# Expert rows turned by a transposing DMA, and expert weights loaded from ScalarE's queue

### What is the reference?

```python
x = x + _L0_xattn_ref(_layernorm(x, axis=-1), ctx_1024, ctx_1024, ...)
x = x + _L0_ffn_ref(_layernorm(x, axis=-1), L0_ffn_router_w, L0_ffn_w1, L0_ffn_w2)

def _L0_ffn_ref(x, router_w, w1, w2):
    ...
    h = jax.nn.gelu(jnp.einsum('td,edh->teh', xf, w1), approximate=False)   # d 256, h 1024
    y = jnp.einsum('teh,ehd->ted', h, w2)
    out = jnp.einsum('te,ted->td', cw, y)                                   # cw: two nonzero of 8
```

### Which lines change?

The plain row load becomes a transposing one: `rows_d` is read as fp16 (128 rows of 512) and arrives turned in `xcol[0]`; ScalarE copies it to `xcol[1]`, and VectorE from there to `xT`. TensorE's `turn` and the fp16 identity go. In DRAM the prepared weights lie as [expert, 8 pieces, 128, 1024] instead of [expert, 128, 8192], so that the contiguous pieces are of 2 KB and not of 16 KB; stores and loads follow. The weight loads move from GpSimd's queue to ScalarE's, where each is issued after the first tile of an expert, and the first two ahead of the last batch of attention. Left out of the diff are the names of semaphores and the renumbering of GpSimd's setup, which has one copy fewer.

```diff
@@ -53,7 +53,7 @@
...
     scr = [nc.dram_tensor(f"scr_{n}", [B, NH, PARTS, DH, T], F16).ap() for n in "qk"]
-    wsp = nc.dram_tensor("wsp", [E, P, 8 * HID], F16).ap()
+    wsp = nc.dram_tensor("wsp", [E, 8, P, HID], F16).ap()
     rows_d = nc.dram_tensor("rows_d", [E * REGION, ROWW], F32).ap()
...
@@ -68,7 +68,6 @@
...
         ident = sb("ident", [P, P])
-        ident16 = sb("ident16", [P, P], F16)
         tri = sb("tri", [P, P], BF16)
...
@@ -136,9 +135,7 @@
...
         hl = xnT[:].rearrange("p a b -> p (a b)").bitcast(F16)[:, HID:2 * HID]
-        xrow = sb("xrow", [P, XW])
-        xrow2 = xn[:, 0]
-        xrow16 = xrow2.bitcast(F16)
+        xcol = [sb(f"xcol{k}", [P, 4 * P], F16) for k in range(2)]
         xT = sb("xT", [P, 4 * P], F16)
...
@@ -181,8 +178,12 @@
...
+        def load_weights(eng, e, q):
+            eng.dma_start(whl[q][:].rearrange("p (c n) -> p c n", c=8),
+                          wsp[bass.ds(e, 1)].rearrange("a c p n -> p (a c) n")).then_inc(wld[q], 16)
         A4 = M[1].rearrange("p (q j r) -> p q j r", q=TT, j=4)
-        XT16 = M1[:].bitcast(F16)[:, 0:4 * P]
...
@@ -246,7 +247,8 @@
...
                 c = slice(4 * HID * k, 4 * HID * k + 4 * HID)
-                sp.dma_start(wsp[bass.ds(e, 1), :, c].rearrange("a p n -> p (a n)"), wsh[:, c]).then_inc(S["wprep"], 16)
+                sp.dma_start(wsp[e:e + 1, 4 * k:4 * k + 4].rearrange("a c p n -> p (a c) n"),
+                             wsh[:, c].rearrange("p (c n) -> p c n", c=4)).then_inc(S["wprep"], 16)
...
@@ -321,8 +323,9 @@
...
                 if not isinstance(i, int) or i:
-                    wait(sp, S["xrow_s"], i)
-                sp.dma_start(xrow[:], rows_d[bass.ds(at, P), 0:XW]).then_inc(S["xrow_in"], 16)
+                    wait(sp, S["xcol_s"], i)
+                sp.dma_start_transpose(xcol[0][:].rearrange("p (c n) -> p c n", c=4),
+                                       rows_d[bass.ds(at, P), 0:XW].bitcast(F16)).then_inc(S["xcol_in"], 16)
...
@@ -344,7 +347,7 @@
...
                 load_meta(i)
-            wait(sp, S["xrow_in"], last * 16 + 48)
+            wait(sp, S["xcol_in"], last * 16 + 48)
             wait(sp, S["scat"], last * 16 + 16)
...
@@ -465,11 +467,6 @@
...
-            def load_weights(e, q):
-                pool.dma_start(whl[q][:], wsp[bass.ds(e, 1)].rearrange("a p n -> p (a n)")).then_inc(wld[q], 16)
-            load_weights(0, 0)
-            load_weights(1, 1)
             scatter(B - 2)
...
@@ -479,26 +476,13 @@
...
-            def expert(e, q, first, last=False):
-                lo = pool.value_load(tab[0:1, 0, bass.ds(e, 1)], min_val=0, max_val=MAXT - 1)
-                hi = pool.value_load(tab[0:1, 0, bass.ds(e + 1, 1)], min_val=1, max_val=MAXT)
-                if not first and not last:
-                    wait(pool, S["s2"], lo)
-                    load_weights(e + 1, 1 - q)
-                with pool.Fori(lo, hi) as i:
-                    wait(pool, S["y_s"], 2 * i + 4)
-                    pool.indirect_dma_start(out, bass.IndirectOffsetOnAxis(meta_id[:, 0:1], axis=0), ys, None,
-                                            compute_op=ALU.add).then_inc(S["scat"], 16)
-            expert(0, 0, True)
-            expert(1, 1, False)
-            with pool.Fori(1, E // 2 - 1) as pair:
-                expert(2 * pair, 0, False)
-                expert(2 * pair + 1, 1, False)
-            expert(E - 2, 0, False)
-            expert(E - 1, 1, False, True)
+            last = pool.value_load(tab[0:1, 0, E:E + 1], min_val=8, max_val=MAXT)
+            with pool.Fori(0, last) as i:
+                wait(pool, S["y_s"], 2 * i + 4)
+                pool.indirect_dma_start(out, bass.IndirectOffsetOnAxis(meta_id[:, 0:1], axis=0), ys, None,
+                                        compute_op=ALU.add).then_inc(S["scat"], 16)
...
@@ -673,6 +657,9 @@
...
                 batch(b, False, False)
+            act.wait_ge(S["wprep"], 32 * 2)
+            load_weights(act, 0, 0)
+            load_weights(act, 1, 1)
             batch(B - 1, False, True)
...
@@ -691,23 +678,43 @@
...
                 pad(act, e)
-            last = act.value_load(tab[0:1, 0, E:E + 1], min_val=8, max_val=MAXT)
-            def row_copy(i):
-                act.wait_ge(S["xrow_in"], 16 * i + 16)
+            def col_copy(i):
+                act.wait_ge(S["xcol_in"], 16 * i + 16)
                 if not isinstance(i, int) or i:
-                    act.wait_ge(S["t_ps"], i)
-                copy(xrow2, xrow[:]).then_inc(S["xrow_s"], 1)
-            row_copy(0)
-            row_copy(1)
-            with act.Fori(0, last) as i:
+                    act.wait_ge(S["xT_s"], i + 1)
+                copy(xcol[1][:], xcol[0][:]).then_inc(S["xcol_s"], 1)
+            col_copy(0)
+            col_copy(1)
+            def tile(i):
                 for k in range(2):
...
                                          scale=1.0 / WSC).then_inc(S["gelu"], 1)
-                row_copy(i + 2)
+                col_copy(i + 2)
+            def expert(e, q, first, last=False):
+                lo = act.value_load(tab[0:1, 0, bass.ds(e, 1)], min_val=0, max_val=MAXT - 1)
+                hi = act.value_load(tab[0:1, 0, bass.ds(e + 1, 1)], min_val=1, max_val=MAXT)
+                tile(lo)
+                if not first and not last:
+                    wait(act, S["s2"], lo)
+                    load_weights(act, e + 1, 1 - q)
+                with act.If(lo + 1 < hi):
+                    with act.Fori(lo + 1, hi) as i:
+                        tile(i)
+                with act.Else():
+                    pass
+            expert(0, 0, True)
+            expert(1, 1, False)
+            with act.Fori(1, E // 2 - 1) as pair:
+                expert(2 * pair, 0, False)
+                expert(2 * pair + 1, 1, False)
+            expert(E - 2, 0, False)
+            expert(E - 1, 1, False, True)
...
@@ -1030,8 +1037,10 @@
...
             def xT_copy(i):
-                dve.wait_ge(S["t_ps"], i + 1)
-                v.tensor_copy(xT[:], XT16).then_inc(S["xT_s"], 1)
+                if not isinstance(i, int) or i:
+                    dve.wait_ge(S["s1"], 2 * i)
+                dve.wait_ge(S["xcol_s"], i + 1)
+                v.tensor_copy(xT[:], xcol[1][:]).then_inc(S["xT_s"], 1)
...
@@ -1338,14 +1347,6 @@
...
-            def turn(i):
-                pe.wait_ge(S["xrow_s"], i + 1)
-                pe.wait_ge(S["xT_s"], i + 1)
-                for c in range(4):
-                    i_ = tr(XT16[:, P * c:P * c + P], xrow16[:, P * c:P * c + P], ident16[:])
-                i_.then_inc(S["t_ps"], 1)
...
@@ -1385,18 +1386,15 @@
...
                 up(lo, q)
-                turn(lo + 1)
                 if not first:
...
                         up(i, q)
-                        turn(i + 1)
                         down(i - 1, q)
...
-            turn(0)
             expert(0, 0, True)
...
```

More of the change, by code:

```diff
@@ L162, in build @@
             x1_st bn2 ag2 lnv2 y02 nw2 xn2_s xh xl xn2T_ps xn2T_sb lgT_ps lgT_sb lg_ps rtc ex cw_s rank_ps
-            slot idw sct maxT neg fin warm_src ones_s kst_top top_src rw_zero tabs padd w_s w_h w_l wprep xrow_in xrow_s t_ps xT_s
+            slot idw sct maxT neg fin warm_src ones_s kst_top top_src rw_zero tabs padd w_s w_h w_l wprep xcol_in xcol_s xT_s
             s1 gelu hh_s hl_s s2 y_s meta scat ponce wgt plc passed""".split()
@@ L359, in _ @@
                                          pattern=[[-1, P]], channel_multiplier=1), 2)
-            once(nc.gpsimd.tensor_copy(ident16[:], ident[:]), 3)
-            once(nc.gpsimd.memset(eps_t[:], EPS), 4)
-            once(nc.gpsimd.memset(ones[:], 1.0), 5)
+            once(nc.gpsimd.memset(eps_t[:], EPS), 3)
+            once(nc.gpsimd.memset(ones[:], 1.0), 4)
             once(nc.gpsimd.affine_select(out=tri[:], in_=ones[:], compare_op=ALU.is_ge, fill=0.0, base=-1,
-                                         pattern=[[1, P]], channel_multiplier=-1), 6)
+                                         pattern=[[1, P]], channel_multiplier=-1), 5)
@@ L367, in _ @@
             once(nc.gpsimd.iota(iota_e[:], [[0, TT], [1, E]], base=0, channel_multiplier=0,
[L368 to L372, removed]
@@ L373, in _ @@
-            once(nc.gpsimd.memset(tie[:], 0.0), 12)
+                                allow_small_or_imprecise_dtypes=True), 6)
+            once(nc.gpsimd.iota(tok_id[:], [[P, B * TT]], base=0, channel_multiplier=1), 7)
+            once(nc.gpsimd.memset(pad_row[:], 0.0), 8)
+            once(nc.gpsimd.iota(pad_row[:, W_ID:W_ID + 1].bitcast(I32), [[1, 1]], base=N, channel_multiplier=1), 9)
+            once(nc.gpsimd.tensor_scalar(base[:], iota_e[:, 0:2, :], float(REGION), None, ALU.mult), 10)
@@ L374, in _ @@
+            once(nc.gpsimd.memset(tie[:], 0.0), 11)
             once(nc.gpsimd.iota(iota_t[:], [[1, TN]], base=0, channel_multiplier=0,
-                                allow_small_or_imprecise_dtypes=True), 13)
```

(13 more changed lines are left out.)

### Where does the old version spend its time?

One profiled execution on the slowest core, in us unless ns is written; L12 is line 12 of the kernel. 1 busy time (PEld: TensorE's weight loads), 2 busy tenths in 40 slices (PEclk: granted clock), 3 DMA queues, 4 the chain that ended last, 5 costly groups with the idle time before them and its releaser, 6 DMA issues.

```text
span 1019.1 us, 24694 instructions
## 1 busy us (share of the span) xinstructions
PE 924.3 (91%) x8246; PEld 543.0 (53%) x8247; DVE 682.1 (67%) x1555; ACT 494.3 (49%) x961; POOL 400.8 (39%) x387
## 2 busy tenths in 40 slices
PE   7899989988989989899897778999999999999995
PEld 3123323332333322333232337998899989999995
DVE  4788798997988977989675263545455545555553
ACT  3287777866858766688576312222222222222221
POOL 4035243754365446624655340323223232323232
PEclk9699999999989998999897579999999999999999
DMA  5634345255533553536315331343543353544332
GB/s 157 190 124 136 102 155 166 88 175 178 176 117 117 174 168 116 171 119 186 115 66 183 149 101 42 49 121 49 129 128 47 47 125 51 124 67 108 52 46 37
DMA packets 101325, 118.51 MB, mean 116 GB/s; under 512 B 31060, under 2 KB 92020, under 8 KB 98196
## 3 DMA queue, kind: packets, MB, share of 16 engines
q1 hardware_dynamic: 84112, 81.14, 27.5%
q0 software_dynamic: 14064, 34.51, 14.4%
q10 hardware_dynamic: 3092, 2.15, 0.7%
HBM read 69.29 MB, written 48.17 MB: 115 GB/s over the span
## 4 chain that ended last, share of the span: by engine, by line
PE 53%; DVE 14%; DMA 11%; POOL 8%; issue 8%; SPq 3%; ACT 1%; POOLq 0%; DVEq 0%; ACTq 0%
PE PV L1371 15%; PE A L1358 14%; DVE mx L756 8%; PE PV L1218 6%; PE A L1193 4%; POOL wsh L406 3%; DMA meta_in<-rows_d 3%; DMA scr_q<-parts 2%; PE Bp L1204 2%; DMA out_rows<-pvs,meta_id 2%; PE M L1094 2%; SPq L224 2%; POOL rows_d L434 2%; POOL wst L404 1%; PE M L1138 1%
## 5 line engine op out<-in xcount | busy, mean ns | idle before, releaser
L756 DVE TENSOR_REDUCE mx<-A 128x1 f32<-128x512 f32 x512 | 336.1, 679 | 68.1 <-PE A L1193 65.7
L645 ACT ACTIVATE pT<-Bp 128x512 f32<-128x512 f32 x512 | 288.2, 597 | 162.4 <-PE Bp L1204 161.2
L492 POOL DMA_INDIRECT out_rows<-pvs,meta_id x68 | 114.1, 1677 | 282.4 <-DVE pvs L1051 271.4
L708 ACT ACTIVATE xt<-A 128x512 f32<-128x512 f32 x136 | 81.3, 598 | 263.8 <-DVE xnT L1044 253.3
L1371 PE MATMUL PV<-whl,xnT 128*128 128x256 f16 x1632 | 189.4, 273 | 10.4 <-DVE xnT L1044 10.4
L1358 PE MATMUL A<-xT,whl 128*128 128x128 f16 x3264 | 194.9, 220 | 2.8 <-DVE xT L1034 2.0
L1358 PEld LDWEIGHTS A<-xT,whl 128*128 128x128 f16 x3264 | 188.6, 98 | 5.8 <-issue 3.2
L1193 PE MATMUL A<-kst,qst 48*128 48x512 f16 x512 | 171.1, 399 | 16.7 <-DVE mx L756 15.6
L1204 PE MATMUL Bp<-qst,kst 50*128 50x512 f16 x512 | 169.4, 402 | 9.3 <-ACT pT L645 5.8
L1371 PEld LDWEIGHTS PV<-whl,xnT 128*128 128x128 f16 x1632 | 156.5, 98 | 28.9 <-DVE xnT L1044 11.9
L1218 PE MATMUL PV<-pT,vaug 128*32 128x512 f32 x1024 | 146.6, 646 | 0.9 <-ACT pT L645 0.9
(11 more groups left out here) (153 smaller groups left out, 880.4 us busy)
## 6 DMA issues: line engine op xcount, KB each, us to landing
wst<-in_w SPq DMA_DIRECT2D x16, 1024.0 KB, 8.1
wsp<-wsh SPq DMA_DIRECT2D x16, 1024.0 KB, 5.2
whl<-wsp POOLq DMA_DIRECT2D x8, 2048.0 KB, 8.7
xrow<-rows_d SPq DMA_DIRECT2D x71, 128.0 KB, 2.2
ct<-in_ctxT SPq DMA_DIRECT2D x8, 512.0 KB, 4.2
scr_k<-parts SPq DMA_DIRECT2D x32, 128.0 KB
kst<-scr_k SPq DMA_DIRECT2D x64, 64.0 KB, 1.9
scr_q<-parts SPq DMA_DIRECT2D x32, 128.0 KB
```

The costliest lines, as they stand in the source:

```text
L492: pool.indirect_dma_start(out, bass.IndirectOffsetOnAxis(meta_id[:, 0:1], axis=0), ys, None, compute_op=ALU.add).then_inc(S["scat"], 16)
L645: nc.scalar.activation(pT[:, s % 2, HEADS[j], :], Bp[:, j % 2, :], ACT.Exp, scale=DH ** -0.5 / UP ** 2).then_inc(S["exp"], 1)
L708: nc.scalar.activation(hf[:, T * k:T * k + T], A[:, k, :], ACT.Gelu, scale=1.0 / WSC).then_inc(S["gelu"], 1)
L756: v.tensor_reduce(mx[:, S_ // 4 % 2, head, qt:qt + 1], A[:, bank["a", k], :], AX.X, ALU.max).then_inc(S["red"], 1)
```

### How long did it take before?

| what | before |
|---|---|
| median of 3 runs | 1020.33 us (1016.6 to 1021.51) |
| the profiled execution, its own time | 1020.71 us |
| its span | 1019.1 us |
| PE busy, share of the span | 924.3 us, 91% |
| DVE, ACT, POOL busy | 682.1, 494.3, 400.8 us |
| mean DMA rate | 116 GB/s |
| chain that ended last, by engine | PE 53%, DVE 14%, DMA 11%, POOL 8%, issue 8% |

### What did the forecast say?

TensorE was taken to pace the expert stage, with the scatter loop close behind. Of 15.6 us saved, 10 to 11 us were counted, packets and transposing pieces as zero: likeliest 1009 us, range 995 to 1042 us.

### What happened to the run time?

New time over old: 1.0178, so slower.

The changed kernel takes 1037.64 us (median of 4 runs, 1037.28 to 1040.34) against 1019.32 us (4 runs) for the kernel before: a ratio of 1.0178, with a 95% interval of 1.0144 to 1.0213. The profiled execution spans 1036.2 us, 17.1 more than before.

What follows compares the result with a forecast made beforehand.

Steps and rivals of the forecast that it cites:

- TensorE's turn removed: Expert stage: taking the turn off TensorE saves 0.23 us a tile, 15.6 us in all, period 5.53 to 5.30 us.
- A second loop close behind, the scatter: Expert stage: scaling waits for the previous scatter, at least 5.28 us a tile; two thirds of the gain counted.
- Packets of 2 KB against a transposing load in more pieces: Weight loads: small transfers pass sooner, the transposing load has more pieces to be held up; the two counted as zero.
- ScalarE's extra issues fall into idle time: ScalarE: the issues added to it fall into its idle time; no cost was given.
- The rival, a transposing load of 6 us: Row load: period at least 6.0 us, kernel 1052 us or more; slower by over 0.5% in all at 0.30.

Runs made afterwards that it cites:

- the weight part alone: Kernel before with only the weight loads' 2 KB pieces, ScalarE queue and moment changed, rows still loaded plainly and turned on TensorE: 1037.8 us, ratio 1.0196.

### Why was the prediction wrong?

It forecast a gain, to 1009 us, and 1037.64 us was measured: slower by 18 us. The main cause is the six weight loads of 2 MB inside the expert stage, which hold up the small transfers of the tiles at hand; the change made them dearer. With the six loads left out (the later experts then reuse the first two experts' weights) the changed kernel takes 0.9863 of the original's time and the original 0.9892, so the loads cost 32 us after the change and 11 us before it; the 21 us between are as large as the loss. That the measured time still lies inside the stated range of 995 to 1042 us is luck: its upper end came from a slow transposing load, which did not come.

- **TensorE's turn removed, 15 us.** Right in mechanism and size: the undisturbed tile went from 5.53 to 5.30 us, 15 us over 67 periods.
- **A second loop close behind, the scatter, which takes a third of that gain.** The loop was rightly seen: with no weight loads in the stage, the copy that starts the scaling waited last for the scatter in 64 tiles of the changed kernel (20 in the original, where 43 waited for TensorE). But it did not lengthen the undisturbed period, which came out at 5.30 us.
- **Packets of 2 KB against a transposing load in more pieces, counted as zero.** This is the step that failed. The prediction expected the finer packets to let small transfers pass the weight loads sooner, the transposing load to be held up more, and the two to cancel; in the runs the change made the six loads 21 us dearer, of which the start of the loads and the clock (below) are parts. The small transfers behind a weight load were held up in pieces of 2 KB (a meta load of 0.5 KB: 8.09 us) as in pieces of 16 KB (7.28 us, original). With the pieces of 16 KB put back in the changed kernel the load landed in 8.2 us instead of 10.7 and the kernel took 1029.83 us: the finer pieces made it worse, if anything, though the intervals of the two ratios overlap. TensorE's gaps grew from 9.5 to 25.7 us.
- **What was not in the sum: when the load starts.** From the issue of a weight load to the copy of `meta_id` that it holds up takes 9.9 us in both kernels (means of the six loads, one profiled execution each). But in the original the load is issued 7.2 us ahead of the up matmuls of the tile that it holds up, in the changed kernel, from ScalarE's queue, 4.9 us ahead. So the copy comes 2.8 us after those up matmuls begin in the original and 5.0 us in the changed kernel, and TensorE's gap at a load grew from 1.3 to 3.9 us. Of these 2.5 us, 2.2 are the later copy. The other 0.3 us are slack that TensorE's faster tile lost: between the first half of VectorE's split and the down matmuls an undisturbed tile has 0.89 us to spare in the original and 0.66 in the changed kernel (medians). Start and hold are not independent, however: with the weight load issued 3.4 us later, it started 6.7 us ahead of the next tile's up matmuls, but the hold became 11.3 us, and the gap was 3.4 us.
- **What was not in the sum: the clock.** In the original the longest such gap was 1.76 us, and the down matmuls after it ran at the granted clock of 1.00 (2.79 us). In the changed kernel the six gaps at the weight loads were 3.09 to 4.57 us long, and each time the down matmuls took 4.28 to 5.30 us, at 0.50 in the stretch measured. That is 11.5 us in all, 1.9 us a load on top of the wait. Gaps and slower matmuls together went from 9.5 to 37.2 us, 27.7 more; less the 15 us gained, and with the stage starting 2.8 us later, that gives 15.5 of the 17.1 us by which the profiled span grew.
- **ScalarE's extra issues fall into idle time.** On ScalarE they do (0.40 us each), but not for the DMA engines. The first two loads, put ahead of the last batch of attention, took up to 18.5 us; the step from the seventh to the eighth load of `xr` (one a batch of attention) took 63.4 to 68.1 us in the five kernels that issue these loads so early, and 61.5 to 62.1 in the three that do not. That is 1 to 6 us which the sum did not hold.
- **The rival, a transposing load of 6 us.** It did not come: undisturbed it lands in 2.6 to 2.8 us. The path to the slower side was the weight load beside it.

The Trainium skill says in DMA: Bandwidth & Descriptors, section Issuing engines are not separate DMA queues, that transfers started by ScalarE, SyncE or GpSimd all end up on the same 16 DMA engines and interleave there. The traces agree that another queue is no way around the hold: with pieces of 16 KB on both, the 2 MB landed in 8.2 us from ScalarE's queue and in 8.7 from GpSimd's (medians of eight loads), and SyncE's small loads were held up in either case.

How the parts share the loss is settled only in part. Undone one after the other, they give 1.0178 with all of the change, 1.0128 with the pieces of 16 KB put back, 1.005 with GpSimd's queue and moment put back as well, and 1 with the plain row load; of the first three, each interval overlaps the next. The transposing load alone gave 1.005 of the original's time, the weight part alone 1.0196, both 1.0178: whether the parts add up can't be told within the intervals. That ScalarE issues the load too early in the tile was a first theory, and it fell: waiting until the tile's meta loads had landed left 1037.84 us, with the next transfers held up instead. No run changed the start of the loads and left the hold as it was, so the split into the later start, the hold and the slack is read from the traces, not tested.

Why the changed kernel without loads is no faster than the original without loads stays partly open. In the two profiled executions its expert stage is 7 us shorter (363.0 against 370.0 us from the first to the last up matmuls) and not 15, for the most part because one tile at the stage's start, whose meta load is issued behind a transposing load that took 4.8 us to land, takes 10.6 us instead of 5.30. And the stage starts 16.6 us later; but the two executions lie at opposite ends of their runs (1007.99 us of 1000.5 to 1007.99, and 997.38 of 997.38 to 1010.16), so the later start can't be put down to the change alone.

### What carries over to other kernels?

Before a bulk load is moved, look at what small transfer is issued while it runs and when that one is due. Price the load by that, not by its own landing time: here the hold was 9.9 us before and after, and a start 2.3 us later against the tile that it holds up turned gaps of 1.3 us into 3.9. In this kernel neither another queue, nor finer pieces, nor a later issue took the hold away. Making TensorE faster removes slack that hid such a hold, here some 0.3 us a load. And add the clock to the price of a wait: here gaps of 3.1 to 4.6 us in the changed kernel cost 1.5 to 2.5 us more in the matmuls behind them, gaps of up to 1.8 us in the original nothing more.

### What did the runs show of the hardware?

- A transfer of 0.5 KB issued 2.0 us after one of 2 MB on another queue landed after 8.09 us, where such loads land in 1.7 us in the median (68 of them). Pieces of 2 KB made the 2 MB slower: 10.7 us (median of the eight loads) against 8.2 with pieces of 16 KB on the same queue.
- The transposing load of 128 KB lands in 2.6 to 2.8 us, the plain one in 2.2 us (median); its issue holds SyncE for 1.22 us (median), against 0.34. The Trainium skill says in Advanced Engine Details and Errata, section X-Bar Transpose (TRN2), that transposing transfers are as fast as regular ones; here, at 128 KB, they were some 0.5 us slower to land, and the measurement decides.
